# A four-layer graph network on 8 cores: the linear part of the elu taken out of the message loop

**Profiler page.** The page is one execution under the profiler, slowest core; times in us unless marked ns, Lnnn a source line. Parts: engine busy times, 40 slices in busy tenths (PEclk is TensorE's granted clock), DMA queues, the critical chain, the costliest instruction groups (busy, mean ns, idle before and its releaser), DMA issues. The chain is left out here.

```text
span 533.3 us, 5826 instructions; the slowest of 8 cores (528.4 to 533.3 us)
## 1 busy us (share of the span) xinstructions
PE 428.1 (80%) x1855; PEld 277.4 (52%) x1855; DVE 407.1 (76%) x624; ACT 350.0 (66%) x536; POOL 230.5 (43%) x171
## 2 busy tenths in 40 slices
PE   2327699999996499999999999999978883375892
PEld 1214433333332267787878777878753763111551
DVE  4136778988999679898989898989954977998123
ACT  3037788888834278888888888888852951744231
POOL 8000648999820601555555555555550002570001
PEclk9999889999999589999999999999998996688797
DMA  6970620000000002211212121121120000000000
GB/s 111 216 234 0 119 42 1 0 1 0 0 2 0 1 0 21 20 21 22 20 21 20 21 22 20 21 21 22 28 33 0 2 1 1 0 0 0 0 2 20
DMA packets 17393, 14.45 MB, mean 27 GB/s; under 512 B 11858, under 2 KB 13010, under 8 KB 17362
## 3 DMA queue, kind: packets, MB, share of 16 engines
q1 hardware_dynamic: 15058, 7.78, 10.3%
q0 software_dynamic: 2304, 6.29, 4.9%
HBM read 15.87 MB, written 0.30 MB: 30 GB/s over the span
## 5 line engine op out<-in xcount | busy, mean ns | idle before, releaser
L985 DVE TENSOR_TENSOR heads_PTl<-heads_T_ps,heads_PTh 128x512 fp32r<-128x512 f32 x128 | 84.6, 685 | 9.8 <-ACT heads_PTh L885 9.4
L885 ACT ACTIVATE heads_PTh<-heads_T_ps 128x512 fp32r<-128x512 f32 x128 | 74.3, 595 | 21.8 <-PE heads_T_ps L810 19.9
L980 DVE CUSTOM_DVE_ANT_0 heads_neg<-heads_S_ps,program_mask 128x1024 f32<-128x1024 f32 x64 | 77.7, 1217 | 11.2 <-PE heads_S_ps L798 10.6
L604 POOL TENSOR_TENSOR messages_y<-messages_y,messages_e 128x1024 f32<-128x1024 f32 x22 | 56.9, 2602 | 61.4 <-ACT messages_e L570 60.8
L894 ACT ACTIVATE heads_P<-heads_neg,heads_nmax 128x1024 f32<-128x1024 f32 x64 | 73.9, 1154 | 9.8 <-DVE heads_nmax L980 9.6
L810 PE MATMUL heads_T_ps<-program_ident,heads_P 128*128 128x128 f32 x512 | 76.5, 272 | 0.0
L798 PE MATMUL heads_S_ps<-heads_x_cols,heads_y_st 128*128 128x512 f32 x256 | 72.6, 409 | 4.4 <-DVE heads_y_st L944 2.0
L810 PEld LDWEIGHTS heads_T_ps<-program_ident,heads_P 128*128 128x128 f32 x512 | 63.5, 140 | 17.6 <-DVE heads_PTl L985 0.6
L821 PE MATMUL heads_O_ps<-heads_PTh,heads_x_rows 128*128 128x512 f32 x128 | 61.6, 481 | 4.1 <-DVE heads_att L951 2.5
L798 PEld LDWEIGHTS heads_S_ps<-heads_x_cols,heads_y_st 128*128 128x128 f32 x256 | 48.6, 194 | 20.4 <-DVE heads_y_st L944 5.0
L500 PE MATMUL messages_g_ps<-messages_part,program_two 128*64 128x512 f32 x120 | 57.7, 604 | 0.1
(11 more groups left out here) (325 smaller groups left out, 824.0 us busy)
## 6 DMA issues: line engine op xcount, KB each, us to landing
program_adjT<-in_adjT_dram POOLq DMA_DIRECT2D x8, 512.0 KB, 22.0
heads_rB<-row_dram SPq DMA_DIRECT2D x16, 256.0 KB, 4.8
program_mask<-in_adj_dram POOLq DMA_DIRECT2D x8, 256.0 KB, 13.0
messages_rdeg_b<-deg_dram SPq DMA_DIRECT2D x1, 512.0 KB, 6.8
program_wT<-in_WhT_dram SPq DMA_DIRECT2D x2, 256.0 KB
program_w_twice<-in_L_gnn_Wh_dram SPq DMA_DIRECT2D x2, 256.0 KB
program_x<-in_x_dram SPq DMA_DIRECT2D x1, 256.0 KB, 5.0
hyper_xT<-in_xT_dram SPq DMA_DIRECT2D x1, 256.0 KB, 9.0
```

The source lines that it names most:

```text
L604: pool.tensor_tensor(ys, ys, es, ALU.add).then_inc(t_pool, 1)
L885: act.activation(PTh[n % 4][:, :], t_bank(t_item(n // 8, n % 8))[:, :], ACT.Copy).then_inc(pt_hi, 1)
L980: dve.tensor_tensor_reduce(neg[i % 2][:, :], S_ps[r % 2][:, :], k.mask[:, i, :], -1.0, 3.0e38, ALU.add, ALU.min, nmax[:, i % 2, :]).then_i ...
L985: dve.tensor_tensor(PTl[n % 4][:, :], t_bank(t_item(n // 8, n % 8))[:, :], PTh[n % 4][:, :].bitcast(F32), ALU.subtract).then_inc(pt_lo, 1)
```

**Old kernel.**

- time, median of 3 runs: 532.28 us (530.25 to 532.51)
- the profiled execution: span of the slowest core: 533.3 us
- spans of the 8 cores in it: 528.4 to 533.3 us
- granted TensorE clock, mean by core: 0.933 to 0.940
- busy: PE, DVE, ACT, POOL: 428.1, 407.1, 350.0, 230.5 us
- busy from 80 to 150 us (70 us of the message loop): PE, DVE, ACT, POOL: 70.00, 62.86, 61.12, 61.93 us

**Reference program.**

```python
h = x @ W
agg = jnp.einsum('ben,bnf->bef', alpha, h)                      # alpha: softmax over the nodes of an edge
beta = jax.nn.sigmoid((h @ a_gn)[:, None, :] + (agg @ a_ge)[:, :, None])
all_he = beta[..., None] * h[:, None, :, :] + (1.0 - beta[..., None]) * agg[:, :, None, :]
industry = jnp.einsum('nm,bmf->bnf', adj / deg, x @ W_ind)
all_he = jax.nn.elu(all_he)
se = attn_scores(jax.nn.elu(agg))                               # tanh(f @ fcW + fcb) @ av
coefs1 = jax.nn.softmax(jnp.where(H[None, :, :] > 0, se[:, None, :], NEG), axis=-1)
g = jnp.einsum('bne,benf->bnf', coefs1, all_he)
pair = jnp.stack([industry, g], axis=2)
coefs2 = jax.nn.softmax(attn_scores(pair), axis=-1)
out = jnp.einsum('bnk,bnkf->bnf', coefs2, pair)
```

**Modification.** With z = y + agg, elu(z) = z + r + exp(-r) - 1, where r = relu(-z). Before, the loop formed the whole elu, by one of three ways for different pairs. Now the loop forms only r + exp(-r): two ScalarE passes, then one add, on VectorE for pairs 7, 15, 23, 30 and 31 and on GpSimd for the other 27. The weighted sum of z is made outside: the sum of coefficient * beta, times h, (`kept`, `straight`) and a matmul of agg with coefficient * (1 - beta) (`rest`), which opens the accumulation in `g_ps`. In the tail VectorE, and no longer ScalarE, takes g out of PSUM, ahead of its mask operations, and the first `squares` move on TensorE behind the last sums. The tail's tiles now share the buffers of y.

```diff
-        by_vector = [s for s in range(PAIRS) if s % 4 == 0 or s >= PAIRS - 2]
+        by_vector = [s for s in range(PAIRS) if s % 8 == 7 or s >= PAIRS - 2]
...
@@ tensor
                     if j == 0:
                         pe.wait_ge(ind_done, 2)
+                        pe.wait_ge(rest_done, 1)
+                        for ch in HALVES:
+                            pe.matmul(g_ps[0:F, ch], k.agg_rows[:, 0, :], rest[:, ch], start=True, stop=False)
                     for ch in HALVES:
-                        last = pe.matmul(g_ps[0:F, ch], k.two[:, :], part[j % 4][:, ch], start=(j == 0), stop=False)
+                        last = pe.matmul(g_ps[0:F, ch], k.two[:, :], part[j % 4][:, ch], start=False, stop=False)
...
                     if j == 0:
                         pe.wait_ge(coef_lo, 1)
+                        pe.wait_ge(rest_done, 1)
...
             pe.wait_ge(part_done, PAIRS - 2)
-            pe.wait_ge(late_in, 16 * 23)
-            squares(0)
+            pe.wait_ge(edges_set, 1)
+            for n, ch in enumerate(HALVES):
+                pe.matmul(kept_ps[:, ch], all_edges[:, :], kept[:, ch], start=True, stop=True).then_inc(kept_f, 1)
             for n, ch in enumerate(HALVES):
                 pe.wait_ge(pair_done, n + 1)
                 pe.matmul(g_ps[0:F, ch], k.two[:, :], part[(PAIRS - 2) % 4][:, ch], start=False, stop=True).then_inc(g_added, 1)
+            pe.wait_ge(late_in, 16 * 23)
+            pe.wait_ge(straight_done, 2)
+            squares(0)
...
@@ scalar
-                if s in by_pool and s % 4 == 2:
-                    act.activation(es, ys, ACT.Exp, bias=k.agg[:, 0, s:s + 1]).then_inc(first_done, 1)
-                    act.wait_ge(first_done, s + 1)
-                    act.activation(ys, ys, ACT.Relu, bias=k.agg[:, 0, s:s + 1]).then_inc(e_done, 1)
-                else:
-                    act.activation(es, ys, ACT.Relu, bias=k.agg[:, 1, s:s + 1], scale=-1.0).then_inc(first_done, 1)
-                    if s in by_pool:
-                        act.activation(ys, ys, ACT.Relu, bias=k.agg[:, 0, s:s + 1])
-                    act.wait_ge(first_done, s + 1)
-                    act.activation(es, es, ACT.Exp, scale=-1.0).then_inc(e_done, 1)
+                act.activation(ys, ys, ACT.Relu, bias=k.agg[:, 1, s:s + 1], scale=-1.0).then_inc(first_done, 1)
+                act.wait_ge(first_done, s + 1)
+                act.activation(es, ys, ACT.Exp, scale=-1.0).then_inc(e_done, 1)
...
-            for n, ch in enumerate(HALVES):
-                act.wait_ge(g_added, PAIRS - 1 + n)
-                act.activation(g[:, ch], g_ps[0:F, ch], ACT.Copy, bias=-1.0).then_inc(g_done, 1)
...
@@ gpsimd
-                if s % 4 == 2:
-                    pool.tensor_scalar(es, es, 1.0, None, ALU.min).then_inc(clamped, 1)
-                    pool.wait_ge(clamped, s // 4 + 1)
                 pool.tensor_tensor(ys, ys, es, ALU.add).then_inc(t_pool, 1)
...
@@ vector, at s == 2
                     dve.tensor_tensor(k.coef[64:128, :], coef_ps[0:EDGES, :], k.coef[0:64, :].bitcast(F32), ALU.subtract).then_inc(coef_lo, 1)
+                    dve.tensor_tensor(kept[:, :], coef_ps[0:EDGES, :], k.beta_whole[:, :], ALU.mult).then_inc(kept_done, 1)
+                    dve.wait_ge(kept_done, 1)
+                    dve.tensor_tensor(rest[:, :], coef_ps[0:EDGES, :], kept[:, :], ALU.subtract).then_inc(rest_done, 1)
                 j = s - 2
                 if j in by_vector:
                     dve.wait_ge(e_done, j + 1)
-                    dve.scalar_tensor_tensor(out=y[j % 8][:, :], in0=y[j % 8][:, :], scalar=k.agg[:, 2, j:j + 1], in1=e[j % 4][:, :],
-                                             op0=ALU.add, op1=ALU.max).then_inc(t_vector, 1)
+                    dve.tensor_tensor(y[j % 8][:, :], y[j % 8][:, :], e[j % 4][:, :], ALU.add).then_inc(t_vector, 1)
...
@@ vector, after the loop and the sum of the last two pairs, before the biases and masks
+            for n, ch in enumerate(HALVES):
+                dve.wait_ge(kept_f, n + 1)
+                dve.tensor_tensor(straight[:, ch], kept_ps[:, ch], k.hT[0:F, ch], ALU.mult).then_inc(straight_done, 1)
+            for n, ch in enumerate(HALVES):
+                dve.wait_ge(g_added, PAIRS - 1 + n)
+                dve.wait_ge(straight_done, n + 1)
+                dve.scalar_tensor_tensor(out=g[:, ch], in0=g_ps[0:F, ch], scalar=-1.0, in1=straight[:, ch], op0=ALU.add,
+                                         op1=ALU.add).then_inc(g_done, 1)
```

More of the change, by code:

```diff
@@ L98, in hyperedges @@
         neg = sb("neg", [EDGES, N])
-        p_e = sb("p_e", [EDGES, N])
+        p_e = k.beta_whole
         nmax, rden, qh = (sb(n, [EDGES, 1]) for n in ("nmax", "rden", "qh"))
-        agg2 = sb("agg2", [EDGES, 2, F])
+        agg2 = k.agg_rows
         aggT = sb("aggT", [128, EDGES])
@@ L328, in _ @@
                 dve.tensor_copy(k.agg[p, 0, :], mine)
-                dve.tensor_scalar(k.agg[p, 1, :], mine, -1.0, None, ALU.mult)
-                last = dve.tensor_scalar(k.agg[p, 2, :], mine, 1.0, None, ALU.add)
+                last = dve.tensor_scalar(k.agg[p, 1, :], mine, -1.0, None, ALU.mult)
             last.then_inc(S["agg_parts"], 1)
@@ L412, in messages @@
         av_b = sb("av_b", [128, F])
-        ind, g, o, c = (sb(n, [F, N]) for n in ("ind", "g", "o", "c"))
-        tg, ti = sb("tg", [128, N]), sb("ti", [128, N])
+        ind, kept, all_edges = sb("ind", [F, N]), sb("kept", [EDGES, N]), sb("all_edges", [EDGES, F])
+        ti, tg = sb("ti", [128, N]), y[3]
+        o, c, g = y[0][0:F, :], y[1][0:F, :], y[2][0:F, :]
+        rest, straight = k.beta_whole, c
         beta_ps = [pb(f"beta_ps{i}", [128, N]) for i in range(2)]
@@ L420, in messages @@
         ug_ps, r_ps, G_ps, d_ps = beta_ps[0], beta_ps[0], coef_ps, beta_ps[1][0:F, :]
-        (beta_f, coef_f, y_done, first_done, e_done, t_vector, t_pool, part_done, g_added, clamped, rdeg_in, wide, late_in) = (sem(n) for n in (
-            "beta_f", "coef_f", "y_done", "first_done", "e_done", "t_vector", "t_pool", "part_done", "g_added", "clamped", "rdeg_in", "wide", "late_in"))
+        kept_ps = coef_ps[0:F, :]
+        (beta_f, coef_f, y_done, first_done, e_done, t_vector, t_pool, part_done, g_added, rdeg_in, wide, late_in) = (sem(n) for n in (
+            "beta_f", "coef_f", "y_done", "first_done", "e_done", "t_vector", "t_pool", "part_done", "g_added", "rdeg_in", "wide", "late_in"))
         deg_done, rdeg_done, pair_done, coefT_f, coef_hi, coef_lo = (sem(n) for n in (
@@ L429, in messages @@
             "d_f", "c_done", "mixed", "o_done", "r_f", "r_done", "G_f", "G_hi", "G_lo", "bias_done", "masks"))
+        (kept_done, rest_done, kept_f, straight_done, edges_set) = (sem(n) for n in (
+            "kept_done", "rest_done", "kept_f", "straight_done", "edges_set"))
         norm = LayerNorm(nc, k, sb, sem, r_done)
         block = ctx.enter_context(nc.Block())
-        by_vector = [s for s in range(PAIRS) if s % 4 == 0 or s >= PAIRS - 2]
+        by_vector = [s for s in range(PAIRS) if s % 8 == 7 or s >= PAIRS - 2]
         by_pool = [s for s in range(PAIRS) if s not in by_vector]
@@ L597, in _ @@
         def _(pool):
+            pool.memset(all_edges[:, :], 1.0).then_inc(edges_set, 1)
             for s in by_pool:
@@ L1585, in program @@
             k.coef_rows = sb("coef_rows", [128, NT, EDGES])
-            k.agg = sb("agg", [128, 3, PAIRS])
+            k.beta_whole, k.agg_rows = sb("beta_whole", [EDGES, N]), sb("agg_rows", [EDGES, 2, F])
+            k.agg = sb("agg", [128, 2, PAIRS])
             k.sel = sb("sel", [128, PAIRS, 2, 64], F32R)
```

**Outcome.** New time over old: 1.0224, so slower.

| kernel | median us | ratio to before (95%) |
|---|---|---|
| before, in the same comparison | 531.26 | |
| changed | 544.47 | 1.0224 (1.0192 to 1.0255) |

The change makes the kernel slower by 2.24%, which is 11.9 us on 531.26 (interval 10.2 to 13.5); the two medians lie 13.2 us apart. The profiled execution took 544.67 us; its cores span 533.2 to 542.9 us.

A forecast was written before the change was run, and what follows sets the result against it. The prediction took TensorE to set the message loop's pace, unchanged by the edit. It added 1.9 us for the matmul of the rest and 3.9 for the tail: 5.8 us, rounded down for small savings, 537.8 us, range 534.0 to 541.0.

The forecast's parts named there:

- the matmul of the rest: On TensorE in front of the first sums, where TensorE is already busy: adds about 1.9 us.
- the longer tail: End of the stage: masks and difference stand between g and the subtraction of the tanh, which starts 3.9 us later.
- the message loop itself would neither gain nor lose: Message loop: TensorE's work of a pair stays as it is, so nothing is expected from the loop.
- TensorE sets the pace of the loop: Steady message loop: coefficient spreads start 2.98 us apart; spread, beta and sums follow each other on TensorE without a gap.
- The other engines have slack in each pair: Message loop: removed ScalarE passes, clamps and joins free time only on VectorE, ScalarE and GpSimd, which have slack.
- The two VectorE operations that feed the new matmul: Before the industry scaling: they vanish in VectorE's idle 3.36 us there.
- The way to the other side: Message loop: TensorE's gapless rows hide a wait; 0.3 us a pair over 32 pairs gives about 528.5 us; faster, chance 0.04.

**Why the prediction was wrong.**

The forecast was slower by 5.5 us (537.8 us against 532.28), range 534.0 to 541.0; the kernel took 544.47 us, 2.24% (1.0192 to 1.0255) more than before, 11.9 us. The direction and the two named terms, the matmul of the rest and the longer tail, held, the second a little high. What failed is the step that the message loop itself would neither gain nor lose.

The main cause of the miss, and the largest single part of the loss, is a collision of VectorE with GpSimd at three joins of the loop. A join is the one add with which VectorE, or GpSimd, puts the two parts of a pair together. In the changed kernel the VectorE joins of pairs 7, 15 and 23 begin about 0.6 us after a GpSimd add; they take 2.9 us in place of 1.22, and TensorE starts its next coefficient spread 4.22 to 4.27 us after the last in place of 2.99. That is 3.7 to 3.8 us for the three; the loop grew by 3.7 us in the mean of the cores, from 84.7 to 88.5. With GpSimd's next add made to wait until the join was done, the joins took 1.22 us, the loop 84.7 us, and the kernel 538.5 us, 1.0138 of before: 0.86% back. With the join written in the old form, and the order left as it was, the join still took 2.85 us and the kernel 544.25 us. So the order of the two starts decides, not the form.

Step by step:

- *TensorE sets the pace of the loop, so work taken off the other engines brings nothing.* Right: away from the three joins the spreads stayed 2.99 us apart, as in the rows of before (read there as 2.98), and ScalarE's and GpSimd's saved 14.4 and 11.0 us bought no time.
- *The other engines have slack in each pair, so the loop loses nothing.* Wrong; this is the step that failed. It took each duration as fixed. But by the trace of the kernel before, the removed ScalarE pass had held GpSimd back: GpSimd's add started 0.34 us after the VectorE join, and GpSimd paid (3.17 us in place of 2.39, unseen in the time). Now GpSimd starts first and VectorE pays, whose product TensorE waits for. That the order of the starts makes the loss is shown by the runs; that the missing pass, 1.03 us by that trace, is what turned the order is an estimate, and no run put the pass back. Before, the product behind a join ended 0.4 us ahead of the spread that waits for it; a join of 1.6 us more overran that by 1.2 us, which TensorE lost.
- *The two VectorE operations that feed the new matmul vanish in the wait for the reciprocal degrees.* Right for the two: on cores where the clamp of the degrees took 0.17 us, the scaling of the industry term, which ends that wait, starts 11.6 us after the first transpose of the coefficients, against 12.4 before. But the degrees themselves came later, which the forecast left out. Giving pair 0 to GpSimd moved GpSimd's first add onto the clamp of the degrees, at 0.12 us ahead of it: 2.3 us in place of 0.17 on seven of eight cores, at the head of the chain that this wait is part of. With GpSimd made to wait for the clamp as well as for the three joins, the clamp took 0.17 us on all cores and the kernel 537.2 us, 1.0100 of before against 1.0138 with the joins' wait alone; the two intervals overlap. Over all traces of the changed kernel and its variants, cores with the slow clamp reach their first sums 2.6 us later than cores with the quick one.
- *The matmul of the rest costs 1.9 us in front of the first sums.* Right: 1.83 us from its start to that of the sums.
- *The subtraction of the tanh comes 3.9 us later, with masks and difference behind g, and all later work follows it.* Right in mechanism, a little high: counted from the last product of the loop, the subtraction starts 3.6 us later and the matmul on it 3.3. With the masks left out and GpSimd made to wait at both places, 1.5 us of it went and the kernel took 535.61 us, 1.0062 of before.
- *The way to the other side: TensorE's gapless rows hide a wait on the other engines, and the loop gains 0.3 us a pair.* Nothing of it: away from the joins the pace is the same, 2.99 us.

The account in ratios: 0.86% for the three joins, 0.38% for the clamp, 0.38% for the masks, and 0.62% (3.3 us) left, to which the 1.8 us of the matmul of the rest and the 1.8 us by which the tail stays longer without the masks answer. The two steps of 0.38% are each within the intervals of the runs; what the traces show for them is 2.15 us at the clamp and 1.5 us in the tail. The 0.86% of the joins is clear of the intervals.

The Trainium skill, "SBUF — State Buffer", section "Who interferes with whom", states that a VectorE instruction with two SBUF inputs contends with a GpSimd instruction that reads SBUF, and that "Issue order, not op shape, decides who blocks." The traces agree, both ways: 2.87 us against 1.22 for the join that starts second, 3.17 against 2.39 for the GpSimd add that starts second. VectorE instructions whose second tensor lies in PSUM, the products (1219 ns) and y (1273 ns), keep their time under running GpSimd adds. The clamp shows that two SBUF inputs are not needed for a wait: it reads one SBUF tensor, and took 2.31 us behind a GpSimd add against 0.17.

**What to carry to other kernels.**

Where VectorE and GpSimd both work on SBUF tensors, a duration holds only for the order of their starts: before lightening an engine that feeds GpSimd, look at which VectorE instructions on SBUF its earlier adds will run into (here a join with two SBUF inputs and a clamp with one). A collision shows as a longer instruction, not as idle time: compare the least and the largest duration of the same form, and test it with a wait that makes GpSimd second. Look at small instructions at the head of a long chain too: here one on 8 numbers a partition waited out all but 0.12 us of a 2.41 us GpSimd add.

**What the runs showed of the hardware.**

A VectorE tensor_scalar on 128x8 numbers took 2.31 us in place of 0.17 because a GpSimd add had started 0.12 us ahead; with the add held back until it was done it took 0.17 us on all eight cores. The join and the GpSimd add do not run side by side: the join's 2.87 us are the add's remaining 1.79 us and 1.08 us behind it, and the join alone takes 1.22.
